# A second attention rewritten for pairs of heads on half-array tiles

### What is the reference?

```python
def _L1_xattn_ref(q, kv, x_seqlens, Wq, Wk, Wv, Wo, q_norm_w, k_norm_w):
    qh = (q @ Wq).reshape(b, l, HEADS, HEAD_DIM).transpose(0, 2, 1, 3)
    kh = (kv @ Wk).reshape(b, s, HEADS, HEAD_DIM).transpose(0, 2, 1, 3)
    vh = (kv @ Wv).reshape(b, s, HEADS, HEAD_DIM).transpose(0, 2, 1, 3)
    qh = rms_norm(qh, q_norm_w)
    kh = rms_norm(kh, k_norm_w)
    mask = (jnp.arange(s, dtype=jnp.int32)[None, :] < x_seqlens[:, None])[:, None, None, :]
    scores = jnp.einsum('bhld,bhsd->bhls', qh, kh) * (1.0 / np.sqrt(HEAD_DIM))
    scores = jnp.where(mask, scores, NEG_INF)
    attn = jax.nn.softmax(scores, axis=-1)
    o = jnp.einsum('bhls,bhsd->bhld', attn, vh)
    o = o.transpose(0, 2, 1, 3).reshape(b, l, HEADS * HEAD_DIM)
    return o @ Wo
...
x = x + jnp.tanh(g_xattn[1]) * _L1_xattn_ref(_layernorm(x), ctx_1024, _lenS2, ...)
```

### Which lines change?

The second attention gets a function of its own, without a loop in the program. Heads are taken in pairs: their scores are two fp32 matmuls on 64 rows each, in two PSUM banks, and the queries are no longer stored twice with zeros. The values have v as the weights and the turned probabilities as the moving side; the two heads of a pair write rows 0 to 63 and 64 to 127 of one bank, so that the output comes out turned. The reciprocals of the sums are widened by GpSimd and turned by TensorE in place of the output. The output is added by VectorE.

```diff
-                        else:
-                            last = nc.tensor.matmul(psS[h % (AHEAD + 1)][0:S, 0:KEYS], qT[q][0][:, c, r, :], kT[q][0][:, c, :], start=True, stop=True)
...
-                            last = nc.tensor.matmul(psO[0:S, a, col:col + DH], probsT[0:n, h % 2, t, :],
-                                                    v[q][0:n, t, h * DH:(h + 1) * DH], start=t == 0, stop=t == 2)
...
+def wide_attention_phase(core, given):
...
+    AHEAD = [["k00", "k01"], ["k10", "k11", "q0"], ["q1", "k20", "k21"], [], ["v00", "v01"], ["tq0", "v10", "tk0", "tk1"],
+             ["v11", "tk2", "v20", "tk3"], ["tk4", "v21", "tk5", "tq1", "tk6", "tk7"]]
...
+        psS = [ph.ps(f"psS{j}") for j in range(2)]
+        psT = [ph.ps(f"psT{j}") for j in range(2)]
+        psO = [ph.ps(f"psO{j}") for j in range(2)]
+        psP = [ph.ps(f"psP{j}") for j in range(2)]
...
+                    elif kind[:3] == "inv":
+                        pe.wait_ge(inv_wide, 2 * b + int(kind[3]) + 1)
+                        for j in range(4):
+                            last = nc.tensor.transpose(ps[:, j * S:(j + 1) * S], wide_inv[:, 2 * j:2 * j + 2, :].rearrange("p h d -> p (h d)"),
+                                                       core.ident[0:S, 0:S])
...
+                def scores(pair):
+
+                    b, c = divmod(pair, WC)
+                    need(pe, masked_ready, 2 * pair)
+                    pe.wait_ge(piece_taken, by_act["tq0" if c < 4 else "tq1", b])
+                    pe.wait_ge(piece_taken, by_act[f"tk{c}", b])
+                    for g in range(2):
+                        rows = slice(DH * g, DH * (g + 1))
+                        nc.tensor.matmul(psS[g][0:S, 0:KEYS], qT[rows, c, :], kT[rows, c, :], start=True, stop=True).then_inc(scored, 1)
...
+                def values(pair):
...
+                    pe.wait_ge(probsT_ready, 2 * (pair + 1))
+                    for t, (k0, n) in enumerate(KEY_TILES):
+                        for g in range(2):
+                            col = c * P + g * DH
+                            last = nc.tensor.matmul(psO[half][DH * g:DH * (g + 1), j * S:(j + 1) * S], v[b % 2][0:n, t, col:col + DH],
+                                                    probsT[0:n, (2 * pair + g) % 4, t, :], start=t == 0, stop=t == 2)
+                    last.then_inc(pair_done, 1)
...
+                for pair in range(ALL):
+                    if pair:
+                        values(pair - 1)
+                    if pair + 1 < ALL:
+                        scores(pair + 1)
+                    turn(2 * pair)
+                    turn(2 * pair + 1)
+                    for kind, b in IN_PAIR[pair]:
+                        piece(kind, b)
...
+                for pair in range(ALL):
+                    taken = [piece for piece in IN_PAIR[pair] if piece[0] != "out"]
+                    for g in range(2):
+                        if pair + 1 < ALL:
+                            exp(2 * pair + 2 + g)
+                        for kind, b in taken[1:] if g else taken[:1]:
+                            take(kind, b)
...
+                for pair in range(ALL):
+                    b, p = divmod(pair, WC)
+                    for g in range(2):
+                        if pair + 1 < ALL:
+                            mask(2 * pair + 2 + g)
+                        copy_probs(2 * pair + g)
+                    on = b + 1 < B
+                    if p == 0:
+                        if b:
+                            normalise(b - 1, 1)
+                        if on:
+                            make_off(b + 1)
+                            sum_squares("k00", b + 1)
+                    elif p == 1 and on:
+                        for kind in ("k01", "k10"):
+                            sum_squares(kind, b + 1)
+                    elif p == 2 and on:
+                        for kind in ("k11", "q0"):
+                            sum_squares(kind, b + 1)
+                        scale(1, b + 1)
+                        sum_squares("q1", b + 1)
...
             norm_phase(core, "norm_a1", following=given)
-            attention_phase(core, 1, given)
+            wide_attention_phase(core, given)
```

More of the change, by code:

```diff
@@ L440, in ahead @@
         self.nc.scalar.activation(self.scratch[:], self.half[:, 0:1], self.function).then_inc(self.done, 2)
[L443 to L461, removed]
 def three_products(nc, out, left, right, start, stop):
```

789 lines of the change are left out of this document (297 added, 492 removed).

### What did one profiled run look like?

The page is one execution under the profiler, slowest core; times in us unless marked ns, Lnnn a source line. Parts: engine busy times, 40 slices in busy tenths (PEclk is TensorE's granted clock), DMA queues, the critical chain, the costliest instruction groups (busy, mean ns, idle before and its releaser), DMA issues. The chain is left out here.

```text
span 2275.7 us, 42858 instructions
## 1 busy us (share of the span) xinstructions
PE 1783.8 (78%) x13278; PEld 1449.9 (64%) x13278; DVE 1284.9 (56%) x3113; ACT 1069.0 (47%) x2506; POOL 814.6 (36%) x791
## 2 busy tenths in 40 slices
PE   2899996299948880389999999999999835989950
PEld 1777774277748770267777777777777625888850
DVE  3577775466636653444444445555555354878855
ACT  1677774232115550355555555555555322666620
POOL 2555541100025535243333333333333003666634
PEclk9999997589969995599999999999999956999985
DMA  2000000300026642200000000000000003556632
GB/s 66 23 24 24 24 17 2 97 1 1 0 69 184 184 147 63 87 12 10 7 6 6 6 6 6 6 6 6 6 6 1 1 3 122 197 191 207 202 99 70
DMA packets 72460, 124.91 MB, mean 55 GB/s; under 512 B 16894, under 2 KB 52458, under 8 KB 67242
## 3 DMA queue, kind: packets, MB, share of 16 engines
q1 hardware_dynamic: 54890, 63.07, 9.2%
q0 software_dynamic: 17472, 60.60, 8.4%
HBM read 108.95 MB, written 14.64 MB: 54 GB/s over the span
## 5 line engine op out<-in xcount | busy, mean ns | idle before, releaser
L818 ACT ACTIVATE attn_probs<-attn_masked,attn_least 100x361 f32<-100x361 f32 x256 | 153.0, 598 | 196.8 <-DVE attn_least L1001 194.7
L1001 DVE CUSTOM_DVE_ANT_0 attn_masked<-attn_psS,attn_off 100x361 f32<-100x361 f32 x256 | 135.0, 532 | 182.6 <-PE attn_psS L682 179.2
L1007 DVE COPY attn_probsT<-attn_psT 128x300 f32<-128x300 f32 x256 | 120.1, 469 | 187.5 <-PE attn_psT L689 186.5
L682 PE MATMUL attn_psS<-attn_kT_whole,attn_qT_whole 128*100 128x361 f32 x512 | 201.4, 480 | 0.0
L902 POOL TENSOR_TENSOR attn_rms<-attn_rms,minus_half 100x16 f32<-100x16 f32 (+1 forms) x64 | 186.0, 2906 | 5.3
L1336 DVE CUSTOM_DVE_ANT_0 attn_masked<-attn_psS,attn_off 100x361 f32<-100x361 f32 x256 | 133.5, 527 | 81.2 <-PE attn_psS L1190 81.2
L1289 ACT ACTIVATE attn_probs<-attn_masked,attn_least 100x361 f32<-100x361 f32 x256 | 152.1, 596 | 45.9 <-DVE attn_least L1336 37.7
L701 PE MATMUL attn_psO<-attn_v,attn_probsT 128*100 128x64 f32 (+1 forms) x1536 | 169.9, 247 | 0.1
L701 PEld LDWEIGHTS attn_psO<-attn_v,attn_probsT 128*100 128x100 f32 (+1 forms) x1536 | 157.3, 168 | 1.8 <-DVE attn_probsT L1007 0.2
L689 PEld LDWEIGHTS attn_psT<-identity,attn_probs 100*128 100x128 f32 (+1 forms) x768 | 92.7, 151 | 69.9 <-ACT attn_probs L818 44.0
L689 PE MATMUL attn_psT<-identity,attn_probs 100*128 100x100 f32 (+1 forms) x768 | 113.7, 256 | 19.0 <-ACT attn_probs L818 14.4
(11 more groups left out here) (349 smaller groups left out, 5603.8 us busy)
## 6 DMA issues: line engine op xcount, KB each, us to landing
experts_ew_raw<-in_L_ffn_ew_dram SPq DMA_DIRECT2D x48, 512.0 KB, 5.2
attn_ctx_raw<-in_ctx_dram SPq DMA_DIRECT2D x32, 361.0 KB, 3.1
results_dram<-experts_ys SPq DMA_DIRECT2D x20, 256.0 KB
results_dram<-experts_ys SPq DMA_DIRECT2D x16, 250.0 KB
rows_dram<-x_normed SPq DMA_DIRECT2D x2, 1600.0 KB
shared_w<-in_L_ffn_sw_dram SPq DMA_DIRECT2D x6, 512.0 KB, 6.8
x_tokens<-in_x_dram SPq DMA_DIRECT2D x1, 1600.0 KB
out_dram<-x_tokens SPq DMA_DIRECT2D x4, 400.0 KB
```

Of the source, the lines that this page charges most:

```text
L682: last = nc.tensor.matmul(psS[h % (AHEAD + 1)][0:S, 0:KEYS], qT[q][0][:, c, r, :], kT[q][0][:, c, :], start=True, stop=True)
L818: nc.scalar.activation(probs[:, h % 2, :], masked[:, h % 2, :], ACT.Exp, bias=least[:, h:h + 1], scale=-1.0, accum_out=total[:, h:h + 1]). ...
L1001: nc.vector.tensor_tensor_reduce(masked[:, h % 2, :], psS[h % (AHEAD + 1)][0:S, 0:KEYS], off[:], 1.0, 3e38, ALU.add, ALU.min, least[:, h:h ...
L1007: nc.vector.tensor_copy(probsT[:, h % 2, :, :], psT[h % 2][:, 0:3 * S].rearrange("p (t s) -> p t s", t=3)).then_inc(probsT_ready, 1)
```

### How fast was the old version?

| what | value |
| --- | --- |
| measured time, median of 3 runs | 2272.98 us (2267.95 to 2276.8) |
| profiled execution | 2277.41 us, span 2275.7 us |
| TensorE matmul busy, whole span | 1783.8 us (78%) |
| VectorE busy | 1284.9 us (56%) |
| ScalarE busy | 1069.0 us (47%) |
| GpSimd busy | 814.6 us (36%) |
| scores of the second attention, L682 | 512 matmul records, 201.4 us busy |
| values of the second attention, L701 | 1536 matmul records, 169.9 us busy |

### Faster or slower?

Faster: a run takes 3.6% less time than it did.

The changed kernel takes 2189.06 us (2185.66 to 2193.18, 4 runs) against 2270.72 us for the kernel before, a ratio of 0.9638 with a 95% interval of 0.961 to 0.9665: 81.7 us less. 2177 us was predicted, with a range of 2130 to 2225 us.

A forecast was written before the change was run, and what follows sets the result against it. TensorE was taken to bound the second attention. Scores (0.55 us) and values (0.41 us) save 0.96 us a pair, 123 us over 128 pairs; less 27 us of new waits leaves 96 us, so 2177 us, range 2130 to 2225 us.

The forecast's parts named there:

- TensorE was said to set the pace in the second attention: Second attention: TensorE, busy 96.88 of 100 us, bounds it; shortening its work shortens the kernel until waits between engines take over.
- The scores: Second attention, scores of a pair of heads on 64-row tiles: 0.63 us instead of 1.18, saving 0.55 us a pair.
- That fp32 overlaps on row tiles: Two heads on 64 rows each should stream at once, read from the first attention's 32-row tiles: next round after 0.17 us.
- The values: Second attention, values of a pair: 0.65 us instead of 1.06, with half the matmuls but twice the columns to load; saves 0.41 us.
- New waits: Second attention: TensorE waits more, with two score banks and a VectorE and ScalarE chain; 1.7 us for each of 16 batches, 27 us.
- The strongest way to the other side: Half-array fp32 tiles do not overlap, scores and values cost as before, only new waits remain: about 2300 us; no separate chance given.

### Why was the prediction near, and which of its steps missed?

**The main cause is that TensorE handles two heads at a time on half-array tiles.** With both products put back on the whole array and all else of the change kept, the kernel took 2284.56 us; with tiles for the scores alone 2230.2 us, for the values alone 2252.49 us, and with both 2189.06 us. The tiles bring 95.5 us. The straight code, the pairs and the new order bring nothing on balance: that kernel is 1.0054 of the kernel before (1.0034 to 1.0075), about 12 us slower.

**TensorE was said to set the pace in the second attention.** It did, and still does: 96.88 of 100 us busy before, 95.39 after, at the full granted clock. So time taken off TensorE came off the kernel: from the first scores to the last the second attention takes 745.3 us in place of 819.1, 73.8 us less.

**The scores were the step that missed.** The forecast put a pair at 0.63 us, little over one matmul's streaming time. It takes 0.79 us, from 1.18: 0.39 us a pair and 50 us over 128 pairs, not 70. The overlap of the two heads is complete, since with each pair of scores computed twice the second pair adds only 0.61 us, about what one head cost before (0.59 us). What was left out is the change of tile shape. Where the next group uses other tiles, its first weight load and its first matmul start together, and the load is not hidden under the last group's streaming. The Trainium skill, TensorEngine Tiling (Array Packing), section Key Properties, says that "Mode switching requires drain". The trace agrees: 0.18 us of the 0.79 are gone when no change of shape stands ahead of the matmuls or behind them. Two other runs show one edge alone: the old values take 1.03 us ahead of scores over all 128 rows and 1.12 us ahead of scores on 64 rows, and values with zeros in the other head's columns 1.32 and 1.41 us. The first attention's trace had the sign of it: in a group of three rounds the one in the middle took 0.17 us, the first and the last, at the edges, 0.25 us each (354.02 to 354.27, 354.44 to 354.69), and the prediction read its price from the inside of the group.

**That fp32 overlaps on row tiles was right, but the rows it was read from could not show it.** The prediction took both products of the first attention, on 32-row and on 32-column tiles, for fp32. Its values are; its scores are not, as the kernel splits queries and keys into a high and a low float32r part, and four of those matmuls leave four records, where an fp32 matmul leaves two. For fp32 the overlap on row tiles is shown by the changed kernel and by the 0.61 us of a second pair, not by the trace that the forecast had.

**The values were sized right, the edge ahead of them was not.** A pair was put at 0.65 us and takes 0.66, from 1.06: 0.40 us, 51 us in all. But the change from the full array to 64 columns adds 0.10 us to the full-array matmul ahead of them (0.33 us to the next start where its neighbours stand 0.23 apart), 13 us in all.

**New waits were overestimated, and sought in the wrong place.** 27 us were set aside for the chain of scores and probabilities through VectorE and ScalarE; TensorE's waits for other engines rose from 22.0 to 37.2 us, by 15. Only 8.4 us of them are for VectorE's copies of the turned probabilities; 27.2 us are for ScalarE to empty the two banks of the pieces.

**The start was not foreseen.** From the end of the norm to the first scores it is 40.6 us in place of 49.9: 9 us. It goes with the new structure and not with the tiles, since with both products put back it is 41.7 us. In the kernel before TensorE waits there 3.1 and 5.1 us for the queries and keys that VectorE scales. In the 10 us from 970 us on it is busy for 4.92 us, at a granted clock of 0.52 in the mean, which is little over the lower level, 1.2 GHz. The changed kernel begins with the keys' projections, has no such wait over 0.3 us ahead of its first scores, and is at 1.00, the upper level, from 950 to 980 us. How the 9 us divide between order and clock was not tried.

The sum with what was measured: 50 + 51 - 13 - 15 + 9 = 82 us, and 81.7 us were measured. So close an end is in part chance, as each term is the price of one pair or one profile's total. The forecast of 96 us was 123 - 27; its excess lies in the scores and the edges (33 us too much), and the overestimated waits (12 us) and the start (9 us) gave most of it back. That the time came out within 12 us of the forecast is luck to that extent: the errors were larger and went both ways.

**The strongest way to the other side did not come about.** It was that fp32 tiles on half the array do not overlap, at about 2300 us. The price of a second pair of scores, 0.61 us, shows that they do. The new structure without any tiles gives 2284.56 us, so the estimate of what would be left, 27 us of new waits, was twice the 12 us measured.

What makes up the 12 us that the structure costs without tiles was not isolated. That kernel gains 8 us at the start and loses 20 us from the first scores to the last (838.8 us in place of 819.1). In the stretch from 1060 to 1700 us its TensorE waits 27.3 us for other engines, in the kernel before 16.1 us; 11.4 us of them are for the two copies of the queries that ScalarE writes there, and 7.1 us for VectorE's scaled queries and keys:

```profile
PE attn_psP L994 <- ACT attn_qT L1083: 11.4, 12, 1.0
PE attn_psP L994 <- DVE L_xattn_raw L1145: 7.1, 12, 0.6
```

### What carries over to other kernels?

When TensorE is the bound and a product fills half of its rows or columns, try two of them on half-array tiles: here, in fp32, a second pair of scores cost 0.61 us where one head alone cost 0.59, and scores and values together became 0.8 us shorter per pair of heads. Count the changes of tile shape as a cost of their own, here 0.09 to 0.10 us on the group ahead of a change and 0.18 us for the two ends of the scores, and read them at the edges of a group, from the last start of one shape to the first of the next. Before a rewrite is credited to its new structure, put the operations back and keep the structure: here the structure alone was 12 us slower than the kernel before.

### What was not expected of the hardware?

The price of a small fp32 matmul did not follow the columns that stream alone. Twelve records with 100 weight columns and 64 streaming columns take 1.03 us, 0.086 each; twelve with 128 weight columns and 100 streaming ones take 1.32 us, 0.11 each; twelve with 64 weight columns and 100 streaming ones, two at a time on separate tiles, take 0.66 us. The first two prices stand in the ratio of the weight columns (1.28), and not of the streaming ones (1.56). That would fit values that stood, in the kernel before, at the pace of their weight loads, so that swapping the two sides was part of their gain. It is not shown: no run changed one of the two counts alone on the whole array, and the six transposes of two heads, four of them with 128 weight columns and all with 100 streaming ones, take 0.53 us (1507.13 to 1507.66 in the kernel with both products as before), 0.088 each.

Filling unused columns with zeros was not free here. Values on the whole array with zeros in the other head's columns cost 86 us more than the changed kernel (2275.03 us), twice what putting the old values back costs (41 us).

In the kernel with zeros in both products the granted clock fell to its lower level, 1.2 GHz, for a moment in each batch of the steady loop: 0.58 in the mean of the 4 us from 1432 us on. Before it TensorE had waited, being busy 2.62 of 4 us. The same values group then took 2.36 us (1432.45 to 1434.81) in place of 1.32:

```profile
1431.57 0.53 PE L994 MATMUL attn_psP<-identity,L_xattn_raw 128*128 128x128 f32 x3 [0.95 <-ACT attn_qT L1085]
1432.05 0.56 PE L998 MATMUL attn_psP<-identity,attn_wide_inv 100*128 100x100 f32 x4
1432.45 2.57 PE L1034 MATMUL attn_psO<-attn_probsT,attn_v 128*128 128x100 f32 x12
1434.81 2.01 PE L1013 MATMUL attn_psS<-attn_kT,attn_qT 128*100 128x361 f32 x4
```

A wait of the same length stands in the kernel with both products as before (0.95 us for the queries, 12 of about this length from 1060 to 1700 us). There the clock was at 1.00 in the stretch from 1400 to 1500 us and fell once in the loop, behind one of these waits:

```profile
1566.02 0.53 PE L994 MATMUL attn_psP<-identity,L_xattn_raw 128*128 128x128 f32 x3 [0.95 <-ACT attn_qT L1083]
```

```profile
1567.00:1571.00 4.00, 4.00 (x18) 2.69 (x17) 0.75 (x3) 0.73 (x3) 0.00 (x0) 0.57 0.38 97
```

So the wait alone does not explain it; why the clock fell in every batch of one kernel and in one batch of the other stays open.
